# A transformer layer with attention and routed experts: normalised rows kept in SBUF up to the scatter, the residual sum formed late, flips ahead of the rounding with three projection banks

## The edit

The normalised rows of all chunks stay in one tile in SBUF, `xn_all`, and GpSimd scatters from it; `xn_scratch` is gone. The down weights of the experts are loaded into that same tile, one half when half of the scatters have landed, the other when all have. The residual sum is not stored: its load is replaced by a load of x, and ScalarE forms x(1 + r) - m r from the kept mean m and inverse deviation r in the first attention group. In the projection steps there are three banks instead of two, ScalarE flips step s before it rounds step s - 1, VectorE multiplies by the cosine before it takes `lo`, and in the first 32 steps VectorE does the multiplication by the sine. GpSimd issues all 64 scatters one after the other, and multiplies by the sine from step 32 on. The loops over chunks in `phase_norm` are unrolled.

```diff
-        xn = [m.sb(f"xn{u}", [P, CT, D]) for u in range(2)]
         xn2 = [m.sb(f"xn2_{u}", [P, CT, D]) for u in range(2)]
...
-        res_c = [m.sb(f"res_c{u}", [P, CT, D]) for u in range(2)]
...
-                sp.wait_ge(norm1, CT * (n + 1))
-                sp.sem_inc(passed, 1)
-                sp.dma_start(xn_scratch[n].rearrange("(j p) d -> p j d", p=P), xn[u][:, :, :]).then_inc(kept_x[u], 16)
-                sp.wait_ge(acc_set, n + 1)
-                sp.sem_inc(passed, 1)
-                sp.dma_start(acc_scratch[:, bass.ds(CT * n, CT), :], res_c[u][:, :, :]).then_inc(kept_r[u], 16)
-                if more:
-                    load(i + 1, u)
-
...
+            def keep(n):
+
+                if within(n + 2, chunks):
+                    load(n + 2)
...
+                    xn = xn_all[:, tiles(n), :]
+                    dve.wait_ge(x_loaded[u], 16 * (n // 2 + 1))
+                    norm(n, 0, x_in[u], xn, moments1[:, tiles(n), :], rstd1[:, tiles(n)], norm1)
                     need(dve, turned, 4 * (n - 1))
-                    need(dve, acc_set, n - 1)
-                    need(dve, kept_x[u], 16 * i)
-                    norm(i, u, 0, x_in[u], xn[u], norm1)
                     dve.wait_ge(norm1, CT * (n + 1))
-                    norm(i, u, 1, xn[u], xn2[u], norm2)
-                    if isinstance(n, int) and n == 0:
+                    norm(n, 1, xn, xn2[u], moments2[:, :, :], rstd2[:, :], norm2)
...
-                for which in range(2):
+                for which, rstd in enumerate((rstd1[:, tiles(n)], rstd2[:, :])):
                     pool.wait_ge(small, (4 * CT + 2) * n + (which + 1) * (2 * CT + 1))
-                    nc.gpsimd.tensor_tensor(rstd[:, which, :], var_eps[:, which, :], minus_half[:, :], ALU.pow
+                    nc.gpsimd.tensor_tensor(rstd, var_eps[:, which, :], minus_half[:, :], ALU.pow
                                             ).then_inc(rstd_set, 1)
-                pool.wait_ge(norm1, CT * (n + 1))
-                need(pool, kept_r[u], 16 * i)
-                nc.gpsimd.tensor_tensor(res_c[u][:, :, :], x_in[u][:, :, :], xn[u][:, :, :],
-                                        ALU.add).then_inc(acc_set, 1)
...
-    STAGES = 2
-    SPREAD = FIRST - 4
+    BANKS = 3
+    HALVES = 2
+    HALF_AT = FIRST * 5 // 8
...
-        dn_sb = m.sb("dn_sb", [P, E, F // P, D])
+        dn_sb = xn_all[:, :, :].rearrange("p (e k) d -> p e k d", k=F // P)
...
+            def load_down(n):
+                experts = slice(E // HALVES * n, E // HALVES * (n + 1))
+                sp.wait_ge(scattered[n], 16 * CHOICES * TILES // HALVES)
+                sp.dma_start(dn_sb[:, experts, :, :], w_dn[:, experts, :, :]).then_inc(dn_in, 16)
...
+                if s == HALF_AT:
+                    load_down(0)
                 if s == FIRST - 1:
-                    for n in range(STAGES):
-                        sp.wait_ge(scattered[n], 16 * CHOICES * TILES // STAGES)
+                    sp.wait_ge(scattered[0], 16 * CHOICES * TILES // HALVES)
+                    sp.wait_ge(scattered[1], 16 * CHOICES * TILES // HALVES)
                     load_rows(0)
                     load_rows(1)
+                    load_down(1)
...
-                    need(pe, lo_done, s - 1)
-                    nc.tensor.matmul(pr_bank[s % 2][:, :], qk_sb[pair % 2][:, part, :],
+                    need(pe, lo_done, s - BANKS + 1)
...
+                    if f == 3:
+                        pe.wait_ge(dn_in, 16 * HALVES)
...
                 if s < E:
                     act.dma_start(gu_sb[:, s:s + 1, :, :], w_gu[:, s:s + 1, :, :]).then_inc(experts_in, 16)
-                    act.dma_start(dn_sb[:, s:s + 1, :, :], w_dn[:, s:s + 1, :, :]).then_inc(experts_in, 16)
+                if s < STEPS:
+                    act.wait_ge(pr_done, s + 1)
+                    if s - 2 < FIRST:
+                        need(act, sin_first, s - 1)
+                    else:
+                        act.wait_ge(sin_done, s - 1 - FIRST)
+                    for half in range(2):
+                        to, at = slice(P // 2 * half, P // 2 * (half + 1)), slice(P // 2 * (1 - half), P // 2 * (2 - half))
+                        nc.scalar.activation(turned[s % 2][to, :], pr_bank[s % BANKS][at, :], ACT.Copy).then_inc(flip_done, 1)
                 if 0 <= s - 1 < STEPS:
                     v = (s - 1) % DEEP
                     act.wait_ge(rot_done, s)
                     need(act, lo_done, s - DEEP)
                     need(act, stored[v], 32 * ((s - 1) // DEEP))
-                    nc.scalar.activation(hi[v][:, :], pr_bank[(s - 1) % 2][:, :], ACT.Copy).then_inc(hi_done, 1)
-                if s < STEPS:
-                    act.wait_ge(pr_done, s + 1)
-                    need(act, sin_done, s - 1)
-                    for half in range(2):
-                        to, at = slice(P // 2 * half, P // 2 * (half + 1)), slice(P // 2 * (1 - half), P // 2 * (2 - half))
-                        nc.scalar.activation(turned[s % 2][to, :], pr_bank[s % 2][at, :], ACT.Copy).then_inc(flip_done, 1)
+                    nc.scalar.activation(hi[v][:, :], pr_bank[(s - 1) % BANKS][:, :], ACT.Copy).then_inc(hi_done, 1)
...
             def step(s, f):
                 if 0 <= s - 1 < STEPS:
-                    v = (s - 1) % 2
-                    dve.wait_ge(sin_done, s)
+                    if s - 1 < FIRST:
+                        dve.wait_ge(sin_first, s)
+                    else:
+                        dve.wait_ge(sin_done, s - FIRST)
                     dve.wait_ge(cos_done, s)
-                    nc.vector.tensor_tensor(pr_bank[v][:, :], pr_bank[v][:, :], by_sin[v][:, :], ALU.add).then_inc(rot_done, 1)
+                    bank = pr_bank[(s - 1) % BANKS]
+                    nc.vector.tensor_tensor(bank[:, :], bank[:, :], by_sin[(s - 1) % 2][:, :], ALU.add).then_inc(rot_done, 1)
                 if f is not None and f < SLOT_TILES:
                     dve.wait_ge(xt_done, f + 1)
                     need(dve, g_done, f - 1)
                     nc.vector.tensor_copy(rowsT[f % 2][:, :, :], xt_bank[:, 0:D].rearrange("p (k t) -> p k t", t=P)).then_inc(xt_set, 1)
+                if s < STEPS:
+                    dve.wait_ge(flip_done, 2 * (s + 1))
+                    nc.vector.tensor_tensor(pr_bank[s % BANKS][:, :], pr_bank[s % BANKS][:, :], cos_sb[:, place(s)[2]], ALU.mult).then_inc(cos_done, 1)
+                if s < FIRST:
+                    need(dve, rot_done, s - 1)
+                    nc.vector.tensor_tensor(by_sin[s % 2][:, :], turned[s % 2][:, :], sin_sb[:, place(s)[2]], ALU.mult).then_inc(sin_first, 1)
                 if 0 <= s - 1 < STEPS:
                     v = (s - 1) % DEEP
                     dve.wait_ge(hi_done, s)
                     need(dve, stored[v], 32 * ((s - 1) // DEEP))
-                    nc.vector.tensor_tensor(lo[v][:, :], pr_bank[(s - 1) % 2][:, :], hi[v][:, :], ALU.subtract).then_inc(lo_done, 1)
-                if s < STEPS:
-                    dve.wait_ge(flip_done, 2 * (s + 1))
-                    nc.vector.tensor_tensor(pr_bank[s % 2][:, :], pr_bank[s % 2][:, :], cos_sb[:, place(s)[2]], ALU.mult).then_inc(cos_done, 1)
+                    nc.vector.tensor_tensor(lo[v][:, :], pr_bank[(s - 1) % BANKS][:, :], hi[v][:, :], ALU.subtract).then_inc(lo_done, 1)
                 if f is not None and 0 <= f - 1 < SLOT_TILES:
...
-
-            def scatter(at, choice):
-
-                n, u = at // CT, at // CT % STAGES
-                if at % CT == 0 and choice == 0:
-                    pool.wait_ge(staged[u], 16 * (n // STAGES + 1))
-                if at % CT == 2 and choice == 0 and 0 < n < TILES // CT - 1:
-                    pool.wait_ge(scattered[1 - u], 16 * CHOICES * CT * ((n - 1) // STAGES + 1))
-                    load_stage(n + 1)
-                nc.gpsimd.indirect_dma_start(slot_rows, bass.IndirectOffsetOnAxis(ap=slots[:, choice, at:at + 1], axis=0),
-                                             stage[u][:, at % CT, :], None).then_inc(scattered[u], 16)
-
-            def step(s, f):
-                if s < STEPS:
-                    pool.wait_ge(flip_done, 2 * (s + 1))
-                    need(pool, rot_done, s - 1)
-                    nc.gpsimd.tensor_tensor(by_sin[s % 2][:, :], turned[s % 2][:, :], sin_sb[:, place(s)[2]], ALU.mult).then_inc(sin_done, 1)
-                if s == 0:
-                    pool.wait_ge(slots_set, 1)
-                if s < SPREAD:
-                    for k in range(CHOICES * TILES * s // SPREAD, CHOICES * TILES * (s + 1) // SPREAD):
-                        scatter(k // CHOICES, k % CHOICES)
-
-            for n in range(STAGES):
-                load_stage(n)
-            each(step)
-
-
-def phase_attention(nc, identity, row_mask, w_out, qk_scratch, v_scratch, acc_scratch, y_rows, slots, weights, out):
+            pool.wait_ge(slots_set, 1)
+            for t in range(TILES):
+                for choice in range(CHOICES):
```

(118 more changed lines are left out.)

43 lines of the change are left out of this document (17 added, 26 removed).

## The computation

```python
def layer(x):                                    # x: 2 x 2048 x 256
    xn = layernorm(x)                            # no scale, no bias
    return x + attention(xn) + experts(xn)

def attention(xn):                               # its own residual is xn
    h = layernorm(xn) * ln_scale + ln_bias
    c_q, c_kv = h @ w_down_q.T, h @ w_down_kv.T  # latent width 128
    q, k, v = c_q @ w_up_q.T, c_kv @ w_up_k.T, c_kv @ w_up_v.T   # 16 heads of 64
    q, k = rotate(q), rotate(k)                  # rotary, over all 64
    return softmax(q @ k.T / 8) @ v @ w_out.T + xn

def experts(xn):
    top_vals, top_idx = top_k(xn @ router_w, 2)  # of 16 experts
    gate, up = split(xn @ w_gate_up[e])          # for the chosen experts e
    return sum(softmax(top_vals) * ((silu(gate) * up) @ w_down[e]))
```

## The kernel as it stood

| what | value |
|---|---|
| median of 3 runs | 3077.0 us (3075.33 to 3078.36) |
| the profiled execution's own time | 3075.65 us |
| its span in the trace | 3073.7 us |
| TensorE busy | 2855.4 us (93%) |
| GpSimd busy | 2435.9 us (79%) |
| VectorE busy | 2358.6 us (77%) |
| ScalarE busy | 1455.4 us (47%) |
| moved by DMA | 269.02 MB, mean 88 GB/s |

### Profiler output for the unedited kernel

One profiled execution on the slowest core, in us unless ns is written; L12 is line 12 of the kernel. 1 busy time (PEld: TensorE's weight loads), 2 busy tenths in 40 slices (PEclk: granted clock), 3 DMA queues, 4 the chain that ended last, 5 costly groups with the idle time before them and its releaser, 6 DMA issues.

```text
span 3073.7 us, 51637 instructions
## 1 busy us (share of the span) xinstructions
PE 2855.4 (93%) x17540; PEld 1574.6 (51%) x17540; DVE 2358.6 (77%) x2619; ACT 1455.4 (47%) x1812; POOL 2435.9 (79%) x1193
## 2 busy tenths in 40 slices
PE   7944888996999999999999999999999999999996
PEld 4411444553555555555555555555555555555553
DVE  6645666665888888888888877888888888888873
ACT  3333666663444555444444544444455444454442
POOL 2158333333999999989998998999899999999997
PEclk9955899996999999999999999999999999999998
DMA  7887555557020202020211202020202020211100
GB/s 270 318 303 250 180 195 190 198 188 205 18 61 18 63 18 61 25 62 18 61 41 39 61 23 57 27 61 18 62 18 63 25 62 18 61 44 35 47 11 23
DMA packets 138244, 269.02 MB, mean 88 GB/s; under 512 B 17753, under 2 KB 71897, under 8 KB 133474
## 3 DMA queue, kind: packets, MB, share of 16 engines
q1 hardware_dynamic: 124898, 221.29, 23.7%
q0 software_dynamic: 7296, 20.98, 2.1%
q10 hardware_dynamic: 5760, 23.07, 2.0%
HBM read 135.25 MB, written 125.83 MB: 85 GB/s over the span
## 4 chain that ended last, share of the span: by engine, by line
PE 72%; POOL 2%; DVE 1%; issue 1%; DMA 0%; ACT 0%; POOLq 0%; SPq 0%; ACTq 0%; DVEq 0%
PE s_bank L974 28%; PE s_bank L955 23%; PE a_bank L939 8%; PE s_bank L961 7%; PE s_bank L1007 4%; POOL sums L1177 2%; PE s_bank L982 2%; DVE maxes L1060 1%; PE s_bank L995 0%; DMA k_hl<-qk_scratch 0%; ACT probs L1043 0%; POOLq L776 0%; POOL y_in L1164 0%; SPq L864 0%; SPq L868 0%
## 5 line engine op out<-in xcount | busy, mean ns | idle before, releaser
L1177 POOL TENSOR_TENSOR sums<-sums,probs 128x1024 f32<-128x1024 f32 x704 | 1786.2, 2537 | 66.7
L1060 DVE TENSOR_REDUCE maxes<-a_bank 128x2 f32<-128x1024 f32 x1024 | 1198.6, 1223 | 131.7 <-PE a_bank L939 129.9
L1043 ACT ACTIVATE probs<-s_bank 128x1024 f32<-128x1024 f32 x1024 | 1049.8, 1027 | 236.4 <-PE s_bank L961 129.4
L974 PE MATMUL s_bank<-probs,v_sb 128*64 128x512 f32 x4096 | 925.1, 594 | 0.3 <-ACT probs L1043 0.3
L955 PE MATMUL s_bank<-q_hl,k_hl 64*128 64x512 f32 x6144 | 901.6, 398 | 9.9 <-ACT probs L1043 9.8
L955 PEld LDWEIGHTS s_bank<-q_hl,k_hl 64*128 64x128 f32 x6144 | 516.2, 185 | 233.7 <-ACT probs L1043 162.1
L974 PEld LDWEIGHTS s_bank<-probs,v_sb 128*64 128x64 f32 x4096 | 286.3, 137 | 508.8 <-issue 478.4
L1047 ACT ACTIVATE o_raw<-s_bank 128x512 f32<-128x512 f32 x64 | 38.3, 598 | 1013.6 <-PE s_bank L974 1013.6
L939 PE MATMUL a_bank<-k_hl,q_hl 64*128 64x512 f32 x2048 | 418.1, 403 | 24.3 <-DMA k_hl<-qk_scratch 18.0
L961 PE MATMUL s_bank<-row_max,ones_row 64*128 64x512 f32 x2048 | 404.8, 390 | 0.0
L752 POOL TENSOR_TENSOR by_sin<-turned,sin_sb 128x512 f32<-128x512 f32 x128 | 162.8, 1272 | 272.9 <-ACT turned L633 272.6
(11 more groups left out here) (113 smaller groups left out, 2114.7 us busy)
## 6 DMA issues: line engine op xcount, KB each, us to landing
qk_scratch<-hi SPq DMA_DIRECT2D x128, 256.0 KB, 2.0
qk_scratch<-lo SPq DMA_DIRECT2D x128, 256.0 KB, 2.1
q_hl<-qk_scratch SPq DMA_DIRECT2D x256, 128.0 KB, 2.7
k_hl<-qk_scratch SPq DMA_DIRECT2D x64, 512.0 KB, 8.8
v_scratch<-v_c SPq DMA_DIRECT2D x8, 2048.0 KB, 7.4
v_sb<-v_scratch SPq DMA_DIRECT2D x64, 256.0 KB, 10.9
slot_rows<-zeros ACTq DMA_DIRECT2D x8, 1280.0 KB, 9.6
rows<-slot_rows SPq DMA_DIRECT2D x80, 128.0 KB, 2.4
```

Source lines behind the costliest of these rows:

```text
L974: mm = nc.tensor.matmul(own(c, 0)[DH * u:DH * (u + 1), 0, :], v_sb[w][:, u, s, :], probs[:, 2 * s + u, :], start=(s == 0), stop=(s == KT - 1))
L1043: nc.scalar.activation(probs[:, 2 * s:2 * s + 2, :], own(c, s)[:, :, :], ACT.Exp, scale=SCALE).then_inc(exp_done, 1)
L1060: nc.vector.tensor_reduce(maxes[:, :, s // 4, s % 4:s % 4 + 1], a_bank[s % 2][:, :, :], AX.X, ALU.max).then_inc(max_done, 1)
L1177: nc.gpsimd.tensor_tensor(total[:, :, :], probs[:, 0:2, :] if n == 1 else total[:, :, :], term, ALU.add).then_inc(add_done, 1)
```

## A guess before measuring

It took GpSimd, then transfers, to bound the first 32 steps, with TensorE 90% busy in tile steps and 98.6% in attention. 3077 - 34 - 22 - 10 + 1 = 3012 us, between 2985 and 3045.

## Timing with the edit

The edit saved 2.6% of the run time.

The changed kernel takes 2997.7 us (median of 4 runs, 2992.7 to 2999.9) against 3077.7 us before: 0.9742 of the time, with a 95% interval of 0.9729 to 0.9755, so 80 us less. The profiled executions span 3073.7 and 2997.0 us, 76.7 apart, and the table cuts both spans at the same four events. Each number is a difference of two starts or ends in the timelines.

A forecast was written before the change was run, and what follows sets the result against it.

The forecast's parts named there:

- First 32 steps: First 32 projection steps: sine to VectorE, transfers then tightest at 99 us; 104 us taken against 139, saving 34.
- four passes of VectorE: First 32 projection steps: with the sine, VectorE needs four passes of about 0.70 us, 2.8 us a step against 4.3.
- 5 us for friction: First 32 projection steps: transfers of 35.7 MB at 362 GB/s need 99 us; the forecast took 104 us.
- Tile steps: 96 steps with expert tiles: third bank and flip ahead of hi win back 22 of TensorE's 33.1 us wait for lo.
- Normalisation: Normalisation stage: two 4.2 MB stores and GpSimd's sum go, so TensorE's 34 us of idle time shrink by perhaps 10.
- Attention: Attention stage: 32 small activations fall into ScalarE's slack behind the first group, plus 1 us.
- The rival named: First 32 steps: unpaced scatters starve the stores, keeping 139 us; with delayed lo about 3090 us in all; slower 0.03.
- Its other half: 96 tile steps: hi, now behind the flip, delays lo by 0.2 us in each; part of the 3090 us rival.

## Afterwards

### Why the prediction was right, and where its steps were not

The main cause of the measured 80 us is two holds that were taken off in the experts' function. The order of ScalarE and VectorE with a third bank, put into the kernel before alone, brought it from 3077 to 3026.0 us, 51 less. The sine's move from GpSimd to VectorE in the first 32 steps, with the scatters freed by it, is the rest: with the sine put back on GpSimd and all else as changed the kernel took 3023.8 us, 26 us more than changed. Keeping the rows in SBUF and forming the residual late gave nothing by themselves that these runs can tell: 3023.8 us with them and without the sine's move, 3026.0 us without both, and the intervals of the two ratios overlap almost wholly. That comparison is rough: in the first of the two the attention stage was 10.3 us shorter, which, as told below, these runs do not tie to the change.

The prediction said faster, 3012 us in a range of 2985 to 3045. The direction and the range held, in part by luck. Two of its terms had the wrong sign: normalisation came out 19.4 us worse than predicted and attention 9.8 us better. The two terms of the experts' function were 10.7 and 11.7 us too small. Because these errors partly cancelled, the forecast ended 14 us from the measured time.

First 32 steps: predicted 104 us after 139, measured 94 (152.4 to 107.7 us from the first projection to the first tile). The mechanism was right: GpSimd had held the stage with sine and scatters, and the transfers were the next limit. The DMA share is 0.97 at 367 GB/s, and ScalarE waits 18.7 us in this stage for stores of `lo` to land. The size was off in two small ways. The prediction added four passes of VectorE at their duration of 0.70 us to 2.8 us a step; instructions that follow one another without a wait start every 0.60 us, as here in VectorE's timeline of the changed kernel, so that four passes need 2.4.

```profile
189.89 0.68 DVE L688 TENSOR_TENSOR by_sin<-turned,sin_sb 128x512 f32<-128x512 f32 x1
190.49 0.68 DVE L693 TENSOR_TENSOR lo<-pr_bank,hi 128x512 fp32r<-128x512 f32 x1
191.09 0.69 DVE L678 TENSOR_TENSOR pr_bank<-pr_bank,by_sin 128x512 f32<-128x512 f32 x1
```

The last steps of the stage came every 2.65 us, and there VectorE was not the limit. TensorE waited for `lo` in each:

```profile
269.51 2.08 PE L542 MATMUL pr_bank<-cT,qk_second 128*128 128x512 f32 x2 [0.57 <-DVE lo L693]
272.16 2.07 PE L542 MATMUL pr_bank<-cT,qk_second 128*128 128x512 f32 x2 [0.57 <-DVE lo L693]
```

Projection (2.08 us at a granted clock of 0.50), flip, cosine, sine and `lo` make a round of 5.29 us. Three banks close it every second step; in the changed kernel with two banks every step took the whole 5.29 us.

And the prediction added 5 us for friction on top of its 99 us of transfers; 34.5 MB at 367 GB/s took the 94 us of the stage.

Tile steps: predicted 22 us out of the 33.1 us in which TensorE waited for `lo`; measured 33.7. TensorE's idle time fell by only 20.0 us (40.3 to 20.3), since other handoffs did show, 17.4 us of waiting for rows among them. The other 13.7 us are busy time (346.2 to 332.5), which the prediction had left out: two projections back to back took 1.88 us against 1.02 and 1.10 apart, and the granted clock of the stretch was 0.98 instead of 0.96. The prediction gave the gain to the third bank and called the flip ahead of the rounding a help for the same. Neither does it alone: changed but with two banks the tile steps took 387.3 us, changed but with the old order 392.4, against 386.5 before and 352.8 with both. The kernel before went round sum, `hi`, flip, sine, sum in 3.94 us per step. TensorE needs 3.88 us for a step with a tile and about 0.9 for one without, so the wait showed only at every sixth step, 16 times, and read like a shortage of banks. The new order takes `hi` out of that round; the third bank keeps it from coming back through `lo`. With both, TensorE's own work is the limit, 332.5 of 352.8 us.

Normalisation: predicted 10 us shorter, measured 9.4 longer. This step failed. It counted what left the stage (two stores of 4.2 MB, GpSimd's sum) and did not read where the loads of x had gone on SyncE's queue: behind the wait for the previous chunk's values, one chunk later than before. VectorE waited 23.1 us for x. The granted clock fell too, from 0.92 to 0.88, and TensorE's busy time grew from 131 to 136 us. With the loads put back one chunk earlier VectorE waited 4.4 us for x, the clock was 0.96 with TensorE busy for 123 us, the first projection came at 148.6 us, and the kernel took 2975.8 us, 0.9665 of the time before. So the change in this stage held a gain of about 17 us, and the place of one load turned it into a loss.

What the removed sum had cost shows in VectorE's groups. Its second normalisation, before with GpSimd's sum and then after:

```profile
L275 DVE TENSOR_SCALAR xn<-xn,moments,rstd 128x256 f32<-128x256 f32 x32 | 27.2, 909 | 9.0 <-POOL rstd L366 9.0
...
L370 POOL TENSOR_TENSOR res_c<-x_in,xn 128x1024 f32<-128x1024 f32 x8 | 18.8, 2349 | 0.0
```

```profile
L238 DVE TENSOR_SCALAR xn<-xn_all,moments,rstd 128x256 f32<-128x256 f32 x32 | 11.0, 407 | 9.0 <-POOL rstd L326 9.0
```

The same instruction took 909 ns on average while GpSimd formed the residual sum beside it (8 times 2349 ns) and takes 407 ns now. The first normalisation, which came ahead of that sum, took 407 ns in the kernel before as well. The Trainium skill, "GPSIMD Engine Reference", section "Key points", says that GpSimd shares its SBUF interfaces with VectorE; the trace agrees, with these 16 us of VectorE.

Attention: predicted 1 us longer, measured 8.8 shorter. The 32 activations took 15.8 us, VectorE waited 4.9 us for them, and the second group took 39.5 us instead of 36.2. The wait alone does not make it so: with the earlier loads of x VectorE waited 4.8 us and the second group took 35.8. The gain is at the end: from the last output copy to the end of the span it is 27.9 us before and 14.4 after. The last of GpSimd's sums, on which the end waits, before and after, each with ScalarE's last copy:

```profile
3058.78 2.34 POOL L1177 TENSOR_TENSOR sums<-sums,pair_sum 128x1024 f32<-128x1024 f32 x1
```

```profile
3045.84 0.60 ACT L1047 ACTIVATE o_raw<-s_bank 128x512 f32<-128x512 f32 x1 [15.70 <-PE s_bank L974]
```

```profile
2982.82 2.34 POOL L1143 TENSOR_TENSOR sums<-sums,pair_sum 128x1024 f32<-128x1024 f32 x1
```

```profile
2982.62 0.60 ACT L1011 ACTIVATE o_raw<-s_bank 128x512 f32<-128x512 f32 x1 [15.71 <-PE s_bank L932]
```

GpSimd ended its sums 15.3 us behind the start of the copy before and 2.5 us after. The kernels with two banks and with the sine back on GpSimd also ended short (14.4 us), those with the old order and with the earlier loads of x, which form the residual in the same way, ended long (25.5 and 27.7 us). The short ends go with a second group of about 39 us, the long ones with about 36. The backlog grows in steps: in the kernel before it is 4.7 us after the first group and reaches 15 us over five places, some 290 us apart, at which GpSimd stands still and waits for nothing that the profile shows. In the changed kernel these places cost next to nothing, as GpSimd's waits in the attention stage show, before and then after:

```profile
POOL slot_now L1161 <- issue: 24.2, 5, 7.0
```

```profile
POOL slot_now L1127 <- issue: 3.7, 5, 1.2
```

All kernels here with a long end have 20.5 to 24.2 us there, those with a short end 3.8 us or less. Why the same places cost more in some kernels is not settled. So 8.8 us of this result should not be put down to the change.

The rival named, scatters that fill the DMA engines and starve the stores, was there in part: the share of 0.97 and the 18.7 us of waiting for stores are that. It cost some steps a microsecond or two and did not undo the gain. Its other half, `lo` delayed behind the flip, did not show: TensorE never waited for `lo` in the tile steps.

### What to carry to other kernels

A wait that shows only at every sixth step need not belong to that step: lay out one step on all engines, follow the chain from an instruction to its own next turn, and compare its length with what the fullest engine needs. Where the chain is longer, ask which link can leave it, and whether enough buffers remain once it has; here the order without the bank (387 us) and the bank without the order (392 us) each gave nothing in the tile steps. When transfers are taken off a queue that runs in order, read the new place of those that stay: a load that had stood ahead of a long wait ended up behind it and cost more than the removed stores gave.

### What the runs showed of the hardware

Durations of VectorE instructions overlap: of 128x512 passes that last 0.68 to 0.70 us one starts every 0.60 us when nothing is waited for. A sum of durations is then 15% too long.

Where VectorE and GpSimd met on SBUF, one of the two ran at its usual speed and the other lasted until it had ended. In the first attention group VectorE's 128x256 addition and GpSimd's 128x1024 sum met, and in the changed kernel (the first two fences below) the addition started 0.04 us ahead and took 2.69 us, ending 0.28 us behind the sum; with the loads of x earlier (the last two) it started 0.06 us ahead and took 0.48 us, and the sum 2.66.

```profile
712.32 2.69 DVE L1096 SCALAR_TENSOR_TENSOR acc<-y_in,weights,acc 128x256 f32<-128x256 f32 x1 [4.86 <-ACT acc L1007]
```

```profile
712.36 2.37 POOL L1143 TENSOR_TENSOR sums<-sums,pair_sum 128x1024 f32<-128x1024 f32 x1
```

```profile
682.71 0.48 DVE L1097 SCALAR_TENSOR_TENSOR acc<-y_in,weights,acc 128x256 f32<-128x256 f32 x1 [4.83 <-ACT acc L1008]
```

```profile
682.77 2.66 POOL L1144 TENSOR_TENSOR sums<-sums,pair_sum 128x1024 f32<-128x1024 f32 x1
```

In both the addition's record starts first, by a few hundredths of a microsecond, so these records do not show what decides which of the two is stretched. In the five kernels that form the residual late, the stretched addition (2.3 to 2.7 us) goes with the short end of the attention stage in three, and the short one (0.48 and 0.49 us) with the long end in two. That the one causes the other is not shown.
